# Small matmul operands laid out over all 128 partitions, zero but for the rows in use

### What does this kernel compute?

```python
x = x + tanh(g_xattn[0]) * L0_xattn(layernorm(x), ctx, mask0)   # ... @ Wo.T + bo
x = x + tanh(g_ffn[0])   * L0_moe(layernorm(x))                 # top 2 of 8 experts, gelu
x = x + tanh(g_xattn[1]) * L1_xattn(layernorm(x), ctx, mask1)   # q, k, v and out each with a bias
x = x + tanh(g_ffn[1])   * L1_ffn(layernorm(x))                 # real(ifft(fft(x) @ w)) + bias
```

### Which lines change?

Three operands get 128 partitions: the bias rows and the flags become tiles of 128 partitions that VectorE sets to zero at the start, and whose first two partitions are then filled as before; the zeros come from a tile that was already zero on all partitions. The matmuls then read all 128 partitions of both operands. Where the stationary or moving operand is ones on 128 partitions, the other is zero outside the rows in use.

```diff
--- before.py
+++ after.py
@@ -183,8 +183,8 @@
         wat = sb("wat", [P, NW, 2, KC, D], F16)
         ctxs = sb("ctxs", [P, 2, KC, NB * S2], F16)
         bkq = sb("bkq", [P, KC], F32)
-        brows = sb("brows", [2, len(BIASES), D], F16)
-        nfT = sb("nfT", [2, S], BF16)
+        brows = sb("brows", [P, len(BIASES), D], F16)
+        nfT = sb("nfT", [P, S], BF16)
         mf = sb("mf", [P, KC, D], F32)
 
         xin = sb("xin", [P, 2, QT, D], F32)
@@ -513,7 +513,7 @@
                 sp.dma_start(rows(x1_d, b.i * S), x1[:, b.par]).then_inc(s_x1st[b.par], 16)
 
             sp.wait_ge(s.dve_setup, 2)
-            sp.dma_start(brows[:], brow16).then_inc(s.bias_rows_in, 16)
+            sp.dma_start(brows[0:2], brow16).then_inc(s.bias_rows_in, 16)
             base(at(0, 0))
             spread(at(0, 0))
             sp.wait_ge(s.normed, 1)
@@ -921,7 +921,7 @@
             h_norm(at(1, 0))
             h_hi(at(1, 0))
             act.wait_ge(s.unmasked_turned, 1)
-            act.activation(nfT[:], b_top[0:2, 384:512].bitcast(BF16),
+            act.activation(nfT[0:2], b_top[0:2, 384:512].bitcast(BF16),
                            ACT.Copy).then_inc(s.unmasked_ready, 1)
             v_hi(at(1, 0))
             q_hi(at(1, 0))
@@ -1164,6 +1164,8 @@
 
 
             dve.wait_ge(s.consts_in, 16)
+            dve.memset(brows[:], 0.0)
+            dve.memset(nfT[:], 0.0)
             dve.tensor_copy(identb[:], ident)
             dve.tensor_copy(utb[:], cst[:, C_UT:C_UT + P])
             dve.tensor_copy(oneb[:], cst[:, C_ONE:C_ONE + P])
@@ -1365,7 +1367,7 @@
                                   wat[:, 4 * b.layer + 1, i, c, m * P:(m + 1) * P],
                                   ctxs[:, j, c, bass.ds(b.i * S2, S2)], start=n == 0, stop=n == 5)
                 if b.layer:
-                    pe.matmul(b_small[0:S2, 160:416], oneb[0:2, 0:S2], brows[:, B_VALUE], start=True, stop=False)
+                    pe.matmul(b_small[0:S2, 160:416], oneb[:, 0:S2], brows[:, B_VALUE], start=True, stop=False)
                 for n, (c, i, j) in enumerate([(c, i, j) for c in range(KC) for i, j in PASSES]):
                     last = pe.matmul(b_small[0:S2, 160:416], ctxs[:, i, c, bass.ds(b.i * S2, S2)],
                                      wat[:, 4 * b.layer + 2, j, c], start=n == 0 and not b.layer, stop=n == 5)
@@ -1430,7 +1432,7 @@
                     if not (isinstance(b.n, int) and b.n < 1):
                         pe.wait_ge(s.attended, b.n)
                     pe.wait_ge(s.values_spread, KC * b.n + 1)
-                    flat = zeros[:].rearrange("p t n -> p (t n)")[0:1, P:P + H * (DH + 1)].bitcast(F16)
+                    flat = zeros[:].rearrange("p t n -> p (t n)")[:, P:P + H * (DH + 1)].bitcast(F16)
                     for t in range(QT):
                         pe.matmul(b_pv[t][:, 0:H * (DH + 1)], flat[:, 0:P], flat[:, 0:H * (DH + 1)],
                                   start=True, stop=False)
@@ -1456,7 +1458,7 @@
 
             def token_major(lhs, weight, row, done):
                 for t in range(QT):
-                    pe.matmul(b_proj[:, t * D:(t + 1) * D], oneb[0:2, :], brows[:, row], start=True, stop=False)
+                    pe.matmul(b_proj[:, t * D:(t + 1) * D], oneb[:], brows[:, row], start=True, stop=False)
                     for c in range(KC):
                         last = pe.matmul(b_proj[:, t * D:(t + 1) * D], lhs[:, c, t * P:(t + 1) * P],
                                          weight[:, c], start=False, stop=c == KC - 1)
```

### Where does the old version spend its time?

How to read it: one execution, slowest core, us unless ns; L and a number is a source line. 1 busy time by engine, 2 the same in 40 slices (tenths; PEclk the granted TensorE clock), 3 DMA queues, 4 the chain that set the end, 5 groups by cost and what they waited for, 6 DMA issues and landing times.

```text
span 1387.7 us, 34874 instructions
## 1 busy us (share of the span) xinstructions
PE 1251.8 (90%) x11942; PEld 1011.3 (73%) x11943; DVE 894.1 (64%) x2613; ACT 579.5 (42%) x1232; POOL 287.8 (21%) x474
## 2 busy tenths in 40 slices
PE   1899999997599899899998989899958999999996
PEld 1577777875478788788786878788845777777774
DVE  3588888875275755656656565655545777777763
ACT  2466666664132322323224232322223555555553
POOL 2044454543100000000000000000023444444410
PEclk9899999997799999999999999999976999999998
DMA  6233343342531210301303121000112222222200
GB/s 206 87 121 128 129 130 130 130 142 94 188 117 34 82 63 30 121 30 38 113 30 113 35 96 50 23 31 30 50 38 79 70 63 83 77 70 67 83 29 23
DMA packets 78987, 112.87 MB, mean 81 GB/s; under 512 B 27394, under 2 KB 47623, under 8 KB 76886
## 3 DMA queue, kind: packets, MB, share of 16 engines
q1 hardware_dynamic: 62550, 59.76, 13.9%
q0 software_dynamic: 10624, 41.95, 9.3%
q10 hardware_dynamic: 5760, 10.49, 2.0%
HBM read 64.54 MB, written 40.89 MB: 76 GB/s over the span
## 4 chain that ended last, share of the span: by engine, by line
PE 67%; issue 18%; DVE 9%; ACT 2%; DMA 2%; SPq 1%; POOL 1%; DVEq 0%; POOLq 0%; ACTq 0%
PE bank L1610 18%; PE bank L1623 8%; PE bank L1412 8%; PE bank L1461 8%; PE bank L1357 4%; PE bank L1337 4%; PE bank L1414 3%; PE bank L1448 3%; PE bank L1388 2%; DVE we L1265 2%; PE bank L1390 2%; DVE bm L1021 2%; PE bank L1459 2%; PE bank L1370 1%; PE bank L1423 1%
## 5 line engine op out<-in xcount | busy, mean ns | idle before, releaser
L1610 PE MATMUL bank<-tiles,we 128*128 128x256 f16 x3456 | 424.7, 277 | 24.2 <-issue 20.5
L1610 PEld LDWEIGHTS bank<-tiles,we 128*128 128x128 f16 x3456 | 340.9, 100 | 78.9 <-issue 34.3
L893 ACT ACTIVATE tiles<-bank 128x256 f32<-128x256 f32 x288 | 110.6, 384 | 379.2 <-PE bank L1610 378.4
L1275 DVE SCALAR_TENSOR_TENSOR tiles<-bank,tiles 128x256 f32<-128x256 f32 x288 | 121.9, 423 | 215.1 <-ACT tiles L893 214.6
L1623 PE MATMUL bank<-we,tiles 128*128 128x256 f16 x1728 | 232.7, 273 | 14.7 <-DVE tiles L1279 13.8
L1623 PEld LDWEIGHTS bank<-we,tiles 128*128 128x128 f16 x1728 | 162.2, 98 | 49.4 <-DVE tiles L1279 26.7
L1412 PE MATMUL bank<-qT,kbd 128*128 128x256 f16 x960 | 152.1, 277 | 4.0 <-issue 2.2
L1021 DVE TENSOR_REDUCE bm<-bank 128x4 bf16<-128x308 f32 x256 | 117.3, 474 | 42.7 <-PE bank L1390 35.0
L1281 DVE TENSOR_TENSOR tiles<-tiles 128x256 f16<-128x256 f32 x288 | 122.6, 426 | 10.1 <-DVE tiles L1279 0.4
L430 DVE TENSOR_TENSOR pr<-pr 128x512 f16<-128x512 f32 x160 | 108.4, 681 | 30.7 <-ACT pr L762 27.8
L1412 PEld LDWEIGHTS bank<-qT,kbd 128*128 128x128 f16 x960 | 93.8, 99 | 22.0 <-issue 2.9
(11 more groups left out here) (182 smaller groups left out, 1795.8 us busy)
## 6 DMA issues: line engine op xcount, KB each, us to landing
expert_out<-zeros SPq DMA_DIRECT2D x16, 768.0 KB, 4.5
tiles<-expert_in SPq DMA_DIRECT2D x37, 256.0 KB, 2.7
wes<-in_guT POOLq DMA_DIRECT2D x9, 1024.0 KB, 5.1
expert_out<-tiles ACTq DMA_DIRECT2D x36, 256.0 KB, 2.0
pr<-in_guT POOLq DMA_DIRECT2D x7, 1024.0 KB
yg<-in_dnT POOLq DMA_DIRECT2D x7, 1024.0 KB
xin<-in_x SPq DMA_DIRECT2D x16, 256.0 KB
xb<-in_x SPq DMA_DIRECT2D x16, 256.0 KB, 2.7
```

Of the source, the lines that this page charges most:

```text
L893: act.activation(ge[:, fc % 2], bank[1 + fc % 3][:, 0:S], ACT.Gelu, scale=INV).then_inc(s.gelu, 1)
L1275: dve.scalar_tensor_tensor(a32[:, fc % 2], bank[1 + fc % 3][:, S:2 * S], INV, ge[:, fc % 2], ALU.mult, ALU.mult).then_inc(s.product, 1)
L1610: last = pe.matmul(bank[1 + fc % 3][:, half * S:(half + 1) * S], gate_up[:, par, c, i, col:col + P], xT[:, j, c], start=n == 0, stop=n == 5)
```

### How fast was the old version?

| what | before |
|---|---|
| time, median of 3 | 1389.6 us |
| profiled execution: its own time, its span | 1389.39 us, 1387.7 us |
| TensorE busy, weight loads busy | 1251.8 us, 1011.3 us |
| VectorE, ScalarE, GpSimd busy | 894.1, 579.5, 287.8 us |
| bias matmuls L1459 (output and Fourier bias), 2 partitions x 256 columns | 96 (32 in layer 0, 64 in layer 1) |
| bias matmuls L1354 (query bias), 2 partitions x 256 | 32 (layer 1) |
| bias matmuls L1368 (value bias), 2 partitions x 256 | 16 (layer 1) |
| zero matmuls L1435, 1 partition x 272 | 64, in 32 pairs (16 pairs a layer) |
| granted TensorE clock, mean of the span | 0.958 |

### Did it help?

The kernel now needs 3.0% less time.

| | before | after |
|---|---|---|
| time, median | 1390.17 us (1387.37 to 1391.7, 10 runs) | 1348.43 us (1342.36 to 1352.06, 9 runs) |
| profiled execution: its own time, its span | 1389.39 us, 1387.7 us | 1348.03 us, 1346.3 us |
| ratio, 95% interval | | 0.9698 (0.9681 to 0.9715) |
| first expert tile turned on TensorE (us of the span) | 373.6 | 363.2 |
| first scores matmul of layer 1, to the end | 1058.8, 328.9 us | 1047.6, 298.7 us |

The kernel is 41.7 us faster. Two thirds and more of it, 30.2 us, lie between the first scores of layer 1 and the end; 10.4 us lie ahead of the first expert tile; the stretch between, 685 us, is the same to within 1 us. Lines of the changed kernel stand two lower (L1461 was L1459, L1463 was L1461, L1437 was L1435, L1359 was L1357, L1356 was L1354, L1370 was L1368).

The account below looks back on a forecast made before the run. The prediction took TensorE to set the pace in layer 1 (busy 304.6 of 318 us). It counted 26 us gained in layer 1 and 4 us in layer 0, 30 us together, giving 1359 us, range 1343 to 1377.

Parts of the forecast that it names:

- loads not hidden before and after a matmul on so few partitions: Both layers: few-partition matmuls expose weight loads; 0.29 us saved per bias matmul, 0.2 per zeros pair or value-bias matmul.
- I count three quarters: Layer 1: 26 us of the 34 us sum counted as gain, the rest going to waits on VectorE and ScalarE.
- TensorE stands idle 1.64 us in a batch: Layer 0: idling on something else swallows part of the 12.5 us sum; a third, 4 us, counted.
- both discounts: Layer 1 counted at three quarters of 34 us, 26 us; layer 0 at a third of 12.5 us, 4 us.
- The way to a slower kernel: Layer 1: without pauses TensorE's granted clock falls from 0.99 to 0.85, costing about 46 us, ending at 1405; slower 0.04.
- the pauses came from element types or bank changes: Milder rival, at the pauses around the small matmuls: partition count not the cause, nothing moves, 1390 us; within 0.2% 0.05.

### Why was the prediction right in its mechanism, and too low in its gain?

**The main cause.** A matmul of up to 64 partitions between matmuls of more than 64 stops the overlap of weight loads and matmuls twice: its own load (91 ns) waits for the matmul ahead, and the next load (190 ns for a float32 one) waits for it. Together that is an estimate of 0.28 us, and a bias matmul with its four float32 matmuls took 1.27 us in the chain before and 0.97 us after, 0.30 us less for each of 128 bias matmuls wherever nothing else is waited for. With the bias and zero matmuls cut to 2, 32 and 64 partitions in the changed kernel it took 1389.6, 1388.8 and 1389.7 us, the time of before; with 65 partitions 1350.8 us; with all 128, 1348.4 us. The two memsets cost nothing that can be seen: they were in the first of these kernels too (1389.6 us against 1389.0 us for the kernel before, timed beside it).

The Trainium skill, "TensorE: Matmul & The Clock Gate", section "LDWEIGHTS (loading the stationary operand)", says that a weight load costs by its columns and not by its partitions. As to partitions this trace nearly agrees: with 128 columns 91 ns on two partitions and 99 ns on 128, with 77 columns 110 and 117 ns. As to columns it does not: the loads of 77 columns took longer than those of 128. The same page, section "The mechanism", says under "What overlaps and what doesn't" that a load overlaps with matmuls in flight only when its row group differs; further up, the same section also lets a load into a background weight buffer be pulled ahead. The runs here do not bear the first out: loads on the same rows overlapped all along, which fits the second, and those that changed between up to 64 rows and more did not. The measurement decides.

**The step "loads not hidden before and after a matmul on so few partitions"** was right, and its size too: 0.29 us was forecast for a bias matmul, 0.30 measured; 0.2 for a pair of zeros, and with the zeros alone widened the batch of layer 1 became 0.2 us shorter; 0.2 for a value-bias matmul, and the chain gives 0.24 (0.23 and 0.78 us for it and the six behind it became 0.11 and 0.66).

**The step "I count three quarters" of layer 1's 34 us** (96 bias matmuls at 0.29 us, 16 value-bias matmuls and 16 pairs of zeros at 0.2) was too cautious. A batch there fell from 19.96 to 18.01 us, 1.95 us, where the full sum of the forecast has 2.1 and the measured terms 2.24 (six bias matmuls at 0.30, 0.2 and 0.24). Over 16 batches 1.95 us are 31 us, where 26 were counted. The rest turned into short waits, which the chain of the changed kernel shows as longer first members of a group:

```profile
1206.19 0.47 PE bank L1414 x3
...
1208.53 0.17 PE bank L1461
...
1216.93 0.22 PE bank L1390
```

Undisturbed, these take 0.33, 0.11 and 0.13 us, so about 0.3 us of this batch is waiting. The last of the three is the wait for VectorE's maxima (L1021) after the zeros. VectorE was busy 68% of layer 1 before and is busy 75% now; it had room on the whole.

**The step that failed is "TensorE stands idle 1.64 us in a batch" in layer 0,** for which only a third of that layer's 12.5 us was counted, 4 us (the sum was 32 bias matmuls at 0.29 us and 16 pairs of zeros at 0.2). That wait stood in one batch, near the end of the layer, and was taken for the rule. The waits of TensorE in layer 0 of the kernel before, from 60 to 345 us (waiter, what it waited for, us in total, times, longest us), say so:

```profile
engine line waited for: us in total, times, longest us
PE bank L1337 <- ACT h L728: 5.2, 2, 4.3
PE bank L1479 <- DVE pick L1073: 2.2, 2, 1.2
PE bank L1412 <- issue: 1.7, 4, 0.5
PE bank L1388 <- issue: 1.6, 1, 1.6
```

"1, 1.6" is one time and its length. All waits listed come to under 14 us of 285, most of them in the last 45 us, where the layer runs out. From 60 to 300 us TensorE was busy 235.7 of 240 us, 98%, against 96% in layer 1 (304.6 of 318 us).

What was lost of layer 0's sum went another way, to a wait that this list does not show. Two bias matmuls and a pair of zeros allow 2 x 0.30 + 0.2 = 0.80 us a batch. In the ten batches in the middle the zeros stood 18.0 us apart before and 17.5 after: 0.5 us was kept. The 0.2 us of the zeros was not, because the matmul of routing scores behind them waits for VectorE's maxima of the scores ahead of them (L1021); in the kernel before this wait was already on the verge, some 0.05 us. With the zeros alone widened these batches took as long as before (17.8 to 18.2 us). Another 0.06 us went to a wait ahead of the first bias matmul. Over 14 batches the zeros moved together by 7.6 us, 0.54 us each, which makes an estimate of 8.6 us for 16, where 4 were counted. The 10.4 us up to the first expert tile hold about 2 us more, ahead of the first zeros and in the last batch; kernels of the same pace differ there by as much, so this part is not put down to the change.

**Why the time fell inside the range all the same.** The forecast was 30 us of gain (1359 us), the measurement 41.7 us, 90% of the full sum of 46.5 us; both discounts were too large, and the range of 1343 to 1377 us was wide enough for the sum with hardly any. The discounts were taken from busy shares and one row; they should have been taken from TensorE's waits over the whole layer, and from the end of the work that each matmul near the zeros waits for.

**The way to a slower kernel did not occur.** TensorE's granted clock was 1.00 (2.4 GHz) in steady layer 1 before (1100 to 1350 us) and 1.00 after (1090 to 1310 us), although the pauses were gone. That the pauses came from element types or bank changes is ruled out as well: the kernels with 64 and 65 partitions have the same types and banks, and differ by 39 us.

**Open.** Two equal small matmuls in a row were tried, which also load equal weights; small ones with different weights, or on different rows of the array, were not, and all small operands here began at partition 0. So the runs show a change between up to 64 and more than 64 partitions, and not what a change within the small ones costs. Why the array behaves so is not shown.

### What carries over to other kernels?

A matmul on a few partitions (a bias row, flags, opening zeros) amid matmuls that fill the array costs more than its columns: here 0.30 us beyond the 0.11 us of its columns when a float32 load follows, 0.2 us beyond them for a pair of zeros with a float16 load behind. Padding its operands with zeros to more than 64 partitions left the loads' busy time where it was (1012.5 us against 1011.3) and took 41.7 us off this kernel. Where padding is not possible, small matmuls side by side should pay the change once in each direction; that is shown here for two equal ones only. Find such places by comparing starts of successive matmuls, not their durations. Take the share that will be realised from the list of the engine's waits over the whole stage, with its counts, not from one batch; and look behind each shortened stretch for a matmul that waits for another engine, because a wait that ends just in time is in no list and takes the gain, as it did with the zeros of layer 0.

### What was not expected of the hardware?

- The cost is a step between 64 and 65 partitions: 1389.67 us against 1350.79 us. Reading 2, 32 or 64 partitions makes no difference, and 65 give what 128 give.
- Small matmuls overlap their loads with each other: with each bias matmul issued twice, the second advanced the chain by 0.11 us, the first by 0.21.
- A matmul on 77 or 112 partitions beside one on 128 costs nothing extra: the 112-partition one advanced the chain by 0.11 us before and after, and twelve short ones on 77 partitions by 0.29 us, as twelve on 128 did by 0.31.
